# Combining the experts' outputs: one token tile per group, and GpSimd takes the last addition

### What does this kernel compute?

```python
gated = u * jax.nn.silu(g)                                        # per expert
next_states = jnp.einsum('TEF,EFD->TED', gated, down_proj)
next_states = (next_states * router_weights[..., None]).sum(axis=1)   # four weights per token are not zero
...
x = x + s * silu(next_states)                                     # s: the attention's output
```

### What was edited?

A group is one token tile (16 groups instead of 8), and eight plane buffers of half the size rotate. One transfer brings all four planes of a group. VectorE and GpSimd run their operations with lags, so that operations of several groups are in turn: VectorE adds planes 0 and 1 of group q, both sums of group q-1, and multiplies group q-2; GpSimd adds planes 2 and 3 of group q and adds `x` to group q-3. The results have four buffers instead of two, and SyncE issues the stores between the loads, six groups behind.

```diff
@@ -1895,7 +1895,7 @@
         B = 4
         GROUPS = -(-BLOCKS // B)
         RX, RY, EG = 3, 6, 4
-        FG, RP = 2, 4
+        FG, RP, RO = 1, 8, 4
         FGROUPS = NT // FG
         w, wd = sb("w", [P, KT, 2, EXPERTS * FW]), sb("wd", [FW, EXPERTS, DM])
         etab = sb("etab", [1, 2, P], I32)
@@ -1910,7 +1910,7 @@
         y = sb("y", [P, RY, DM])
         pl = sb("pl", [P, RP, TOPK, FG * DM])
         xo, so = sb("xo", [P, FGROUPS, FG * DM]), sb("so", [P, FGROUPS, FG * DM])
-        res = sb("res", [P, 2, FG * DM])
+        res = sb("res", [P, RO, FG * DM])
         two = lambda n, s: [ctx.enter_context(nc.psum_tensor(f"moe_{n}{i}", s, F32)) for i in range(2)]
         px, ph, pt, py = two("px", [P, KT * P]), two("ph", [P, 2 * FW]), two("pt", [P, P]), two("py", [P, DM])
         names = ("tab_in sid_done eq_done pick_done wi_done oid_done xt_turned xt_done hid_done sg_done h_done h_turned ht_done "
@@ -1919,7 +1919,7 @@
          down_done, y_done, added, near_done, far_done, both_done, silu_done, gated_done) = map(sem, names.split())
         w_in, rows_in = [sem(f"w_in{i}") for i in range(EXPERTS // EG)], [sem(f"rows_in{i}") for i in range(RX)]
         sent, planes_in = [sem(f"sent{i}") for i in range(RY)], [sem(f"planes_in{i}") for i in range(RP)]
-        xs_in, out_sent = [sem(f"xs_in{i}") for i in range(FGROUPS)], [sem(f"out_sent{i}") for i in range(2)]
+        xs_in, out_sent = [sem(f"xs_in{i}") for i in range(FGROUPS)], [sem(f"out_sent{i}") for i in range(RO)]
         block = ctx.enter_context(nc.Block())
         L_H, L_U, L_D = 1, 2, 3
         tok = lambda d: d.rearrange("(g t p) d -> g p t d", t=FG, p=P)
@@ -1944,13 +1944,21 @@
 
             for r in range(RY):
                 sp.wait_ge(sent[r], 16 * len(range(r, BLOCKS, RY)))
-            for q in range(FGROUPS):
+            def planes(q):
                 wait(sp, silu_done, q - RP + 1)
-                for k in range(TOPK):
-                    sp.dma_start(pl[:, q % RP, k, :].rearrange("p (t d) -> p t d", d=DM),
-                                 tok(y_d[k * T:(k + 1) * T, :])[q]).then_inc(planes_in[q % RP], 16)
-            for q in range(2):
-                sp.wait_ge(out_sent[q], 16 * FGROUPS // 2)
+                sp.dma_start(pl[:, q % RP, :, :], y_d.rearrange("(k g p) d -> g p k d", k=TOPK, p=P)[q]).then_inc(planes_in[q % RP], 16)
+
+            def store(q):
+                sp.wait_ge(added, q + 1)
+                sp.dma_start(tok(out)[q], res[:, q % RO, :].rearrange("p (t d) -> p t d", d=DM)).then_inc(out_sent[q % RO], 16)
+
+            for q in range(FGROUPS + RP - 2):
+                if q < FGROUPS:
+                    planes(q)
+                if q >= RP - 2:
+                    store(q - RP + 2)
+            for q in range(RO):
+                sp.wait_ge(out_sent[q], 16 * FGROUPS // RO)
 
         @block.tensor
         def _(pe):
@@ -2039,10 +2047,8 @@
                         stage(n - lag)
             for q in range(FGROUPS):
                 act.wait_ge(both_done, q + 1)
-                wait(act, out_sent[q % 2], 16 * (q // 2))
-                act.activation(res[:, q % 2, :], pl[:, q % RP, 0, :], ACT.Silu).then_inc(silu_done, 1)
-                act.wait_ge(added, q + 1)
-                act.dma_start(tok(out)[q], res[:, q % 2, :].rearrange("p (t d) -> p t d", d=DM)).then_inc(out_sent[q % 2], 16)
+                wait(act, out_sent[q % RO], 16 * (q // RO))
+                act.activation(res[:, q % RO, :], pl[:, q % RP, 0, :], ACT.Silu).then_inc(silu_done, 1)
 
         @block.vector
         def _(dve):
@@ -2082,17 +2088,24 @@
                 for stage, lag in ((take_hidden, L_U), (gated, L_H)):
                     if 0 <= n - lag < BLOCKS:
                         stage(n - lag)
-            for q in range(FGROUPS):
-                dve.wait_ge(planes_in[q % RP], 64 * (q // RP + 1))
+            def near(q):
+                dve.wait_ge(planes_in[q % RP], 16 * (q // RP + 1))
                 dve.tensor_tensor(pl[:, q % RP, 0, :], pl[:, q % RP, 0, :], pl[:, q % RP, 1, :], ALU.add).then_inc(near_done, 1)
+
+            def both(q):
                 dve.wait_ge(near_done, q + 1)
                 dve.wait_ge(far_done, q + 1)
                 dve.tensor_tensor(pl[:, q % RP, 0, :], pl[:, q % RP, 0, :], pl[:, q % RP, 2, :], ALU.add).then_inc(both_done, 1)
+
+            def gate(q):
                 dve.wait_ge(silu_done, q + 1)
                 dve.wait_ge(xs_in[q], 32)
-                dve.tensor_tensor(res[:, q % 2, :], res[:, q % 2, :], so[:, q, :], ALU.mult).then_inc(gated_done, 1)
-                dve.wait_ge(gated_done, q + 1)
-                dve.tensor_tensor(res[:, q % 2, :], res[:, q % 2, :], xo[:, q, :], ALU.add).then_inc(added, 1)
+                dve.tensor_tensor(res[:, q % RO, :], res[:, q % RO, :], so[:, q, :], ALU.mult).then_inc(gated_done, 1)
+
+            for q in range(FGROUPS + 2):
+                for stage, lag in ((near, 0), (both, 1), (gate, 2)):
+                    if 0 <= q - lag < FGROUPS:
+                        stage(q - lag)
 
         @block.gpsimd
         def _(pool):
@@ -2105,9 +2118,19 @@
                 pool.wait_ge(oid_done, g + 1)
                 pool.indirect_dma_start(y_d, bass.IndirectOffsetOnAxis(oid[:, g % RX, i:i + 1], axis=0), y[:, n % RY, :], None,
                                         bounds_check=TOPK * T - 1, oob_is_err=False).then_inc(sent[n % RY], 16)
-            for q in range(FGROUPS):
-                pool.wait_ge(planes_in[q % RP], 64 * (q // RP + 1))
+            def far(q):
+                pool.wait_ge(planes_in[q % RP], 16 * (q // RP + 1))
                 pool.tensor_tensor(pl[:, q % RP, 2, :], pl[:, q % RP, 2, :], pl[:, q % RP, 3, :], ALU.add).then_inc(far_done, 1)
+
+            def add_input(q):
+                pool.wait_ge(gated_done, q + 1)
+                pool.wait_ge(xs_in[q], 32)
+                pool.tensor_tensor(res[:, q % RO, :], res[:, q % RO, :], xo[:, q, :], ALU.add).then_inc(added, 1)
+
+            for q in range(FGROUPS + 3):
+                for stage, lag in ((far, 0), (add_input, 3)):
+                    if 0 <= q - lag < FGROUPS:
+                        stage(q - lag)
 
 
 def recurrent_layers(nc, x, w_xg, w_bcdt, conv_bc, dt_prm, prm, w_out, f0_gate, f0_up, f0_down,
```

### What does the profiler show before the change?

The page is one execution under the profiler, slowest core; times in us unless marked ns, Lnnn a source line. Parts: engine busy times, 40 slices in busy tenths (PEclk is TensorE's granted clock), DMA queues, the critical chain, the costliest instruction groups (busy, mean ns, idle before and its releaser), DMA issues. The chain is left out here.

```text
span 1842.6 us, 39755 instructions
## 1 busy us (share of the span) xinstructions
PE 1630.4 (88%) x11430; PEld 1368.7 (74%) x11431; DVE 1368.7 (74%) x2953; ACT 1278.2 (69%) x2399; POOL 932.4 (51%) x935
## 2 busy tenths in 40 slices
PE   7999799999999999999999999824499989959990
PEld 6888588888888888888888888723366666648880
DVE  6574599889988998899889989755486776724445
ACT  6543588888888888888888888612286876836661
POOL 0000367777777777777777777710122323226662
PEclk9999899999999999999999999956699999979995
DMA  3581211111111111111111111041233243349737
GB/s 123 150 214 46 60 46 47 34 41 47 47 35 41 47 47 35 41 47 46 31 46 46 44 31 37 20 147 39 53 78 82 73 98 82 85 144 321 241 100 228
DMA packets 155564, 148.35 MB, mean 81 GB/s; under 512 B 53191, under 2 KB 137934, under 8 KB 155346
## 3 DMA queue, kind: packets, MB, share of 16 engines
q1 hardware_dynamic: 123058, 101.34, 20.6%
q10 hardware_dynamic: 24016, 26.67, 5.1%
q0 software_dynamic: 8400, 19.29, 3.0%
HBM read 90.79 MB, written 47.91 MB: 75 GB/s over the span
## 5 line engine op out<-in xcount | busy, mean ns | idle before, releaser
L1019 DVE SCALAR_TENSOR_TENSOR ssm_y<-ssm_px,ssm_prm,ssm_y 128x511 f32<-128x511 f32 (+2 forms) x384 | 286.3, 746 | 17.2 <-ACT ssm_y L945 8.2
L1098 POOL TENSOR_TENSOR ssm_t<-ssm_t 128x384 f32<-128x384 f32 x128 | 133.1, 1040 | 155.9 <-DVE ssm_t L1067 155.9
L945 ACT ACTIVATE ssm_y<-ssm_px,ssm_prm 128x512 f32<-128x512 f32 x128 | 99.6, 778 | 112.5 <-PE ssm_px L56 112.4
L1579 ACT ACTIVATE at_pe_<-at_sc,at_nm 128x128 f32<-128x128 f32 (+3 forms) x256 | 136.3, 546 | 49.8 <-DVE at_nm L1661 46.6
L1110 POOL TENSOR_TENSOR ssm_h_lo<-ssm_t,ssm_h_hi 128x512 fp32r<-128x512 f32 x128 | 163.7, 1279 | 12.2 <-ACT ssm_h_hi L986 10.7
L1089 POOL TENSOR_TENSOR ssm_xw<-ssm_xdt,ssm_tab 128x384 f32<-128x384 f32 x128 | 106.1, 829 | 121.7 <-DVE ssm_xdt L1028 121.7
L1104 POOL TENSOR_TENSOR ssm_t<-ssm_t,ssm_sg 128x512 f32<-128x512 f32 x128 | 165.5, 1293 | 0.0
L1116 POOL TENSOR_TENSOR sq_acc<-sq_acc,ssm_sq 128x512 f32<-128x512 f32 x128 | 163.9, 1281 | 0.1
L962 ACT ACTIVATE ssm_pd<-ssm_pd 128x1024 f32<-128x1024 f32 x128 | 130.0, 1016 | 45.7 <-PE ssm_pd L871 45.5
L54 PE MATMUL ssm_po<-ssm_wo_hi,ssm_h_hi 128*128 128x256 f32 x512 | 154.4, 302 | 4.9 <-POOL ssm_h_lo L1110 4.9
L1037 DVE TENSOR_TENSOR ssm_m_t<-ssm_pd,cb_m 128x1024 f32<-128x1024 f32 x128 | 155.9, 1218 | 2.3 <-ACT ssm_pd L966 2.3
(11 more groups left out here) (343 smaller groups left out, 4984.0 us busy)
## 6 DMA issues: line engine op xcount, KB each, us to landing
ssm_er<-ecum SPq DMA_DIRECT2D x256, 96.0 KB, 2.7
sorted<-blank ACTq DMA_DIRECT2D x1, 12730.0 KB
moe_xr<-sorted SPq DMA_DIRECT2D x23, 536.0 KB
at_stack<-at_split SPq DMA_DIRECT2D x192, 64.0 KB
first_raw<-in_w_xg SPq DMA_DIRECT2D x16, 512.0 KB, 3.7
moe_pl<-planes SPq DMA_DIRECT2D x32, 256.0 KB, 4.9
ssm_wo_raw<-in_w_out SPq DMA_DIRECT2D x16, 257.0 KB, 3.1
moe_w<-in_f_gate ACTq DMA_DIRECT2D x8, 384.0 KB, 5.7
```

Source lines behind the costliest of these rows:

```text
L1019: dve.scalar_tensor_tensor(y[:, j % 2, i:SEQ], px[:, 0:SEQ - i], prm[:, j, 3 - i:4 - i], y[:, j % 2, i:SEQ], ALU.mult, ALU.add).then_inc(t ...
L1098: pool.tensor_tensor(t2[:, j % R, P:SEQ], t2[:, j % R, P:SEQ], t1[:, j % 2, :], ALU.add).then_inc(hs_done, 1)
L1579: act.activation(pe_[:, u % 4, 0:n], sc[u % 4][:, 0:n], ACT.Exp, bias=nm[:, i, h:h + 1], accum_out=rs[:, i, h:h + 1]).then_inc(exp_done, 1)
```

### How long did it take before?

| what | us |
|---|---|
| time, median of 3 runs (1841.72 to 1843.18) | 1842.1 |
| profiled execution: its own time | 1844.34 |
| profiled execution: its span | 1842.6 |
| combination, first plane load issued, in the span | 1798.62 |
| busy from 1798 to 1843: VectorE | 27.11 |
| the same, GpSimd | 11.59 |
| the same, ScalarE | 5.03 |

### What was predicted before the run?

The combination after the last scatter was taken as bound by VectorE and GpSimd taking turns: 1802.3 + 33.6 + 1.0 + 3.0 = 1839.9 us of span, or 1839.5 us timed, range 1834.5 to 1845.5.

### Did it help?

Run time stayed within half a per cent, up by 0.17%.

| kernel | runs | median us (lowest to highest) |
|---|---|---|
| before | 16 | 1843.89 (1838.60 to 1845.61) |
| changed | 16 | 1846.28 (1845.56 to 1848.18) |

The ratio is 1.0017, with a 95% interval of 1.0010 to 1.0025: slower by about 3 us by the ratio, by 2.4 us by the two medians. The profiled execution of the changed kernel took 1845.81 us, its span is 1844.1 us.

The account below looks back on a forecast made before the run.

Parts of the forecast that it names:

- the turns of VectorE and GpSimd: Combination after the last scatter: engines take turns, three of 0.28 us and two of 0.56 per token tile, 2.1 us taken.
- the length of the combination: After the last scatter: start at about 1802.3 us, sixteen tiles 33.6 us, 1.0 to drain the last tile, 3.0 its store.
- The step that failed: the end: End of the span: put at 1839.9 us, right after the last tile's store of 3.0 us, with no further term.
- the starting point: Whole kernel: 1839.9 us of span taken as 1839.5 us timed, 0.14% less than before.
- The slower side: Combination: no starts overlap in the short operations, 2.5 us per tile, sixteen 40 us, about 1846 us; chance of slower 0.16.

### Why was the prediction wrong?

The main cause: GpSimd's drain at the end of the phase. GpSimd issues the 95 indirect scatters of this phase, and its first drain after them (a drain is an instruction that an engine must get through at the end of a phase before all engines meet) ends 7.8 to 7.9 us after its last work. Before the change that work was the last sum of two planes, which ended at 1831.1 us, and the drain was hidden behind VectorE and the last store. The change gave GpSimd the last operation of the phase, and the drain then stood behind everything: 6.0 us of wait after the last store, where it had been 0.2. The line of the phase's end in the profile, kernel before (duration in ns, then start):

```profile
L1891 POOLq DRAIN  x1: 9641/9641/9641, 1829.3 to 1829.3; - x1
...
L1891 SPq COMPARE_BRANCH  x1: 38/38/38, 1841.5 to 1841.5; - x1
```

and the changed kernel:

```profile
L1891 POOLq DRAIN  x1: 9061/9061/9061, 1834.0 to 1834.0; - x1
L1891 SPq COMPARE_BRANCH  x1: 38/38/38, 1837.0 to 1837.0; - x1
```

The branch is the moment when SyncE has seen the last store land. Before, GpSimd was through at 1838.9 us, 2.6 us ahead of it; now it is through at 1843.1, 6.1 behind it.

Point by point:

- **Forecast:** little or no change, 1839.5 us, 0.14% less, within 1834.5 to 1845.5. **Measured:** 1846.28 us against 1843.89, a ratio of 1.0017 (1.0010 to 1.0025): slower, and 0.8 us outside the range. The ratio itself lies inside the 0.2% that was given the largest chance, but on the other side, and its interval reaches beyond.
- **Right: the turns of VectorE and GpSimd.** The forecast had the two engines exclude each other, with a turn of 0.28 us for VectorE, and took 2.1 us per token tile; it is 2.06. A 128x256 operation of VectorE takes 0.41 us when it begins before GpSimd's, and 0.94 us when it begins during one of GpSimd's, of which 0.28 us lie behind GpSimd's end. The Trainium skill, SBUF — State Buffer, section "SBUF: two separate sides", says of the port pair which the two share that it is an exclusive lock; the 0.94 us agree.
- **Right in sum: the length of the combination.** The forecast put the last store's landing 41.3 us after the first plane load (3.7 to the first sum, 33.6 for the tiles, 1.0 for the last tile's rest, 3.0 for its store). It was 40.2: 4.2 to the first sum, 34.2 to the end of the last addition, 1.8 for the store. The kernel before needed 42.9, so the change did shorten the combination, by 2.7 us.
- **The step that failed: the end.** The sum took the end of the span to be the landing of the last store and put nothing behind it. In the kernel before 1.1 us lay there, and no more only because GpSimd had stopped early; the drain was a second way to the end, 2.6 us shorter than the first, and it was not in the sum. Moving the last addition brought 6.0 us of exposed wait: 7.1 us lay behind the last store, which took back the 2.7 us and 3.3 more. The trace of before holds the drain, at the line of the phase's end and not among the busy rows, as a drain isn't counted as busy.
- **A smaller part: the starting point.** The forecast took its saving from 1842.1 us, the median of three runs; over sixteen runs the kernel before took 1843.89. Of the 6.8 us between forecast and measurement 1.8 are this, and 5.0 the change: 2.4 us more, by the medians, in place of 2.6 less. The forecast also put the time 0.4 us below the span; the profiled execution's own time, 1844.34 us, lies 1.7 above its span of 1842.6.
- **The slower side was named for another reason.** It was to come from operations that do not overlap at all, 2.5 us per tile and 1846 us. That the time came out there is chance: the tile took 2.06.

The runs that show the cause. With nothing changed in the kernel before but the last group's addition moved to GpSimd, the time rose by 6.0 us, to 1849.81, though that addition takes only 0.6 us more there. With one drain of GpSimd added to the changed kernel right behind the last scatter, while GpSimd waits for planes anyway, the time fell by 4.2 us, to 1842.12: the early drain took the 7.8 us, and the last one ended less than 0.1 us after the last addition. With the addition of `x` alone put back on VectorE it fell by 5.7 us, to 1840.63: of 5.3 us in the trace, 3.4 were exposed drain and 1.8 a shorter combination, which fits the fewer turns that GpSimd takes but was not tried apart. The Trainium skill, GPSIMD Engine Reference, section "4.1 Engine selection", sends elementwise additions to VectorE and calls GpSimd about twice as slow on two inputs; here it is 1.26 us against 0.69 at 128x512, which agrees. That price was in the forecast and is not what made the kernel slower.

### What carries over to other kernels?

Before work is moved to an engine, look where that engine's drain ends, not only where its last operation does: for GpSimd, after 95 transfers that it had issued itself, it lay 7.8 us later, and an engine that looks idle at the end of the page may be the one that is about to set the end. Where GpSimd issued transfers, let another engine do the last operation (here 5.7 us less than the changed kernel), or let GpSimd drain at a place where it waits anyway (4.2 us less). A drain in the middle of the scatters, where GpSimd had work to do, gained nothing clear of the noise (1845.85 us). Shortening the chain in front does not help when a second chain ends later; count both.

### What did the runs show of the hardware?

I had not expected a drain to take microseconds. The Trainium skill, VectorE: DVE Perf Modes, section "The DRAIN you can't avoid", puts the drains of a kernel's preamble and postamble at about 12 ns on every engine. The drain here is another, at the end of one of the kernel's own phases: GpSimd's took 9.06 us in the changed kernel, 7.9 of them after its last operation.

In the traces the length goes by the transfers that GpSimd issued since its last drain. In the kernel before, the end of the state-space phase (L747), where it issued none, and the end of the attention phase (L1246), where it issued 64 indirect and 16 plain transfers:

```profile
L747 POOLq DRAIN  x1: 1373/1373/1373, 1206.0 to 1206.0; - x1
```

```profile
L1246 POOLq DRAIN  x1: 6605/6605/6605, 1631.5 to 1631.5; - x1
```

The first ends within 0.1 us of GpSimd's last operation (1204.62 + 2.71 = 1207.33 us). Beyond the last operation, or beyond the drain's start where GpSimd was idle, it is nothing after 0 transfers, 3.9 us after 47 (the end of the changed kernel's phase, with one more drain put in after the 48th of the 95 scatters), 6.6 after 80 and 7.8 after 95: 0.083 us for each transfer, an estimate from these four. The one value beside it is that added drain itself, 5.4 us after 48 transfers, where 4.0 would have been expected; why is open. The price isn't paid while GpSimd idles or computes: before the change its last scatter ended at 1797.4 us, and the drain still ended 7.8 us after the sum that ended at 1831.1. Nor is it a wait for the scatters to land, as that was over before the first plane load. What GpSimd does for a transfer in that time was not tried, nor whether plain and indirect transfers cost alike.
